# Order tables from other durations, and the stacking of the keys issued from ScalarE's queue

## The chip, the cores and the metric

The kernel runs on one core of a Trainium2 chip. The metric is the time of one execution on the device in microseconds (us); the median of the runs counts. The core has five engines with a program each: TensorE (PE in the profile, its weight loads PEld), VectorE (DVE), ScalarE (ACT), GpSimd (POOL) and SyncE (SP), which here does nothing but issue DMAs. They meet at semaphores.

## The reference, cut to what matters

Two layers on `x` (4 batches of 1024 tokens, 256 wide) with a context of 77 tokens. The first is a self-attention with 16 heads of width 16 under a causal mask and a mask by blocks of 64 tokens, then a cross-attention to the context, then a feed-forward part; the second is a wider cross-attention to the same context with a layernorm.

```python
# layer 0
x = layernorm(tgt, n1_g, n1_b)
tgt = tgt + block_sparse_self_attn(x, qkv_w, ...)      # causal softmax, 16 heads of width 16
x = layernorm(tgt, n2_g, n2_b)
tgt = tgt + mha_cross(x, memory, ca_in_w, ...)         # 77 context tokens
x = layernorm(tgt, n3_g, n3_b)
tgt = tgt + relu(x @ ff_w1.T + ff_b1) @ ff_w2.T + ff_b2
# layer 1
out = softmax((Q Wq + bq)(K Wk + bk).T / sqrt(64), masked) (V Wv + bv) @ Wo + bo + Q
return layernorm(out) * ln_g + ln_b
```

## The kernel before, in words

After a setup (weights, operands made of the context, which blocks are kept; 158 us) the kernel has five regions: one that does the self-attention ("heads") of batch 0 alone, a loop of three turns that does the rest of batch b ("post": cross-attention, feed-forward, layer 1) beside the heads of batch b+1, and one that does the post part of the last batch alone. Post works in 8 tiles of 128 tokens.

Heads begin with 8 tiles of x: load (LOAD), layernorm (LN1, NLN1), transpose (LT1). Four of them make a half of 512 tokens, for which TensorE makes queries (QKV, i = 0 and 1), keys (i = 2 and 3) and values (i = 4 to 7). Queries and keys are split into three bf16 parts (HI on ScalarE, RE on VectorE, MI on ScalarE, LO on VectorE; lines 1359 to 1367 and 1251 to 1262). Each of these tiles has a place in a ring of two (`parts`), so the cast HI of a tile waits until the spill of the tile two before it has landed. SPILL (line 915) writes the three parts of a tile to a scratch in DRAM, STACK (line 922) reads them back in four DMAs that place the parts of one head on the partitions of `QS` (queries) or `KS` (keys). A half thus has 4 spills and 4 stack entries of four DMAs each, two for queries and two for keys.

With both in place TensorE makes the MAX tiles (line 989, with the causal mask added on the diagonal at line 991), which VectorE reduces (line 1292): the row maxima of four heads at a time. The MAX tiles of the first four tiles of queries need the first half's stacks, the others both halves'. They are turned into a row of `QS` (ROWS, lines 934 and 936), and then scores, exponentials and the product with the values run (SCT, PV).

Which operation follows which on an engine is not written by hand. `tile_ops` (line 103) lists each operation with its engine, a duration in us, what it needs, and for a DMA a second number, `lands`: how long after its issue its data is there. `LAND` (line 98) is the delay from an engine to a reader on another. `tile_orders` (line 241) is a list scheduler that takes these numbers: always the operation that can start first by the table, at a tie the one with the longest way to the end. The result is one order per engine, which each engine then follows strictly: an operation that waits holds all that stand behind it. The times of the table appear nowhere else; a wrong number makes a less suitable order, never another result. All DMAs of the kernel are issued from SP's queue.

Of the kernel before, what the change touches and what calls it, by code (L numbers as in the profile page):

```python
# [44 lines left out]
G = 4  # L45
# [52 lines left out]
LAND = {"pe": 0.3, "act": 0.18, "dve": 0.1, "pool": 0.15, "sp": 0.0}  # L98
# [4 lines left out]
def tile_ops(post, heads):  # L103
# [15 lines left out]
    def op(eng, name, t, i, us, *after, lands=0.0):  # L119
        ops[eng, name, t, i] = (us, lands, after)  # L120
# [4 lines left out]
    def norm(name, t, reader, *after):  # L125
        op("dve", name, t, 0, 1.05, ("dve", "N" + name, t - 1, 0), *after)
        op("pool", name, t, 0, 0.85, ("dve", name, t, 0))
        op("dve", "N" + name, t, 0, 0.41, ("pool", name, t, 0), ("pe", reader, t - 1, 0))
# [5 lines left out]
    def cross(k, t, query, us, *loads):  # L134
        for c in range(BANKS):
            op("pe", "SC" + k, t, c, us, query, ("pe", "SC" + k, t, c - 1), *loads)
            op("dve", "MX" + k, t, c, 0.47, ("pe", "SC" + k, t, c))
            op("act", "EX" + k, t, c, 0.87, ("dve", "MX" + k, t, c), ("act", "EX" + k, t, c - 1), *each("pe", "PT" + k, t - 1, 3))
        for i in range(2):
            op("dve", "NM" + k, t, i, 1.8, ("act", "EX" + k, t, 2 * i + 1))  # L140
        for i in range(3):
            op("pe", "PT" + k, t, i, 0.43 if i < 2 else 0.22, ("dve", "NM" + k, t, min(i, 1)), ("pe", "PT" + k, t, i - 1))
            op("act", "PT" + k, t, i, 0.52 if i < 2 else 0.31, ("pe", "PT" + k, t, i))
        packed = each("act", "PT" + k, t, 3)
        if k == "0":
            op("pe", "PV0", t, 0, 1.65, ("sp", "LDV0", 0, 0), *packed)
            op("act", "PV0", t, 0, 0.31, ("pe", "PV0", t, 0), ("pe", "CO0", t - 1, 0))
            op("pe", "CO0", t, 0, 0.86, ("act", "PV0", t, 0))
            op("pool", "BO0", t, 0, 0.75, ("dve", "NSAO", t, 0))
            norm("CO0", t, "LT3", ("pe", "CO0", t, 0), ("pool", "BO0", t, 0))  # L150
        else:
            op("pe", "CO1", t, 0, 4.28, ("sp", "LDW1", 0, 0), *packed)
            norm("CO1", t, None, ("pe", "CO1", t, 0))

    def maxima(g, *after):
        before = g - 1
        for m, (_, part, i, hd, per, w) in enumerate(MAX_TILES):
            needs = [("sp", "STACK", hf, x) for hf in range(1 if i < 4 else 2) for x in range(4) if g == 0]
# [3 lines left out]
            op("dve", "MAX", g, m, 0.12 + per * w / 960, ("pe", "MAX", g, m), ("dve", "PARTS", before, 0))  # L162
        op("dve", "PARTS", g, 0, 0.55, *each("dve", "MAX", g, NMT), ("pe", "ROWS", before, 0))
        op("pe", "ROWS", g, 0, 0.1, ("dve", "PARTS", g, 0))
        op("act", "ROWS", g, 0, 0.2, ("pe", "ROWS", g, 0), ("sp", "ROWS", before, 0))
        op("sp", "ROWS", g, 0, 2.7, ("act", "ROWS", g, 0), lands=2.0)
# [9 lines left out]
    for t in range(TT if post else 0):  # L176
        pair = t // 2
        turn("ATT", t, 0.31, [("pe", "SAO", t - 1, 0)])
        op("pe", "SAO", t, 0, 0.86, ("act", "ATT", t, 0))
        norm("SAO", t, "LT2", ("pe", "SAO", t, 0), ("pool", "XB", t, 0))  # L180
        turn("LT2", t, 0.8, [("pe", "CAQ", t - 1, 0)], ("dve", "NSAO", t, 0))
        op("pe", "CAQ", t, 0, 0.86, ("act", "LT2", t, 0))
        op("act", "CAQ", t, 0, 0.6, ("pe", "CAQ", t, 0), *each("pe", "SC0", t - 1, BANKS))
        cross("0", t, ("act", "CAQ", t, 0), 0.52, ("sp", "LDK0", 0, 0))
        op("pool", "BF2", t, 0, 0.75, ("dve", "NCO0", t, 0))
        turn("LT3", t, 0.8, each("pe", "FF1", pair - 1, 4), ("dve", "NCO0", t, 0))
        if t % 2:
            for i in range(4):
                op("pe", "FF1", pair, i, 1.71, ("act", "LT3", t - 1, 0), ("act", "LT3", t, 0))
                op("act", "FF1", pair, i, 0.8, ("pe", "FF1", pair, i), ("pe", "FF2", t - 3, 0), ("pe", "FF2", t - 2, 0), ("pool", "MASK", 0, 0))  # L190
        op("pe", "FF2", t, 0, 3.42, *each("act", "FF1", pair, 4))
        op("dve", "FF2", t, 0, 0.42, ("pe", "FF2", t, 0), ("pool", "BF2", t, 0))
        turn("XT4", t, 0.31, each("pe", "SC1", t - 1, BANKS), ("dve", "FF2", t, 0))
        cross("1", t, ("act", "XT4", t, 0), 1.16, ("sp", "LDA1", 0, 0), ("pool", "MASK", 0, 0))
        op("pool", "FIN", t, 0, 1.45, ("dve", "NCO1", t, 0))
        op("sp", "STORE", t, 0, 0.5, ("pool", "FIN", t, 0), ("sp", "LDX", t - 2, 0), lands=2.5)
        if heads:
            op("sp", "LDX", t, 0, 0.5, ("sp", "STORE", t, 0))
    if heads:
        for g in range(NG):  # L200
            maxima(g, ("sp", "ZERO", 0, 0))
        for k in range(NG * NS):
# [8 lines left out]
            op("pe", "PV", k, 0, 0.2 + n * 0.0017, *each("act", "SCT", k, G), ("pe", "PV", k - 1, 0), *fresh)  # L211
            if s in HALF_END:
                op("act", "OEV", w, 0, 0.52, ("pe", "PV", k, 0), ("pe", "OUT", w - 1, 0), ("dve", "NLN1", TT - 1, 0))
# [1224 lines left out]
```

## Time and profile before

| | us |
|---|---|
| median of 3 runs | 1817.69 (1816.02 to 1820.03) |
| the profiled execution | 1810.2 |
| its span | 1808.5 |
| first region (heads alone) | 158 to 371.5 |
| three turns of the loop | 371.5 to 774.8, to 1177.6, to 1580.4 |
| last region (post alone) | 1580.4 to 1808.5 |

Times in the rows are in us from the start of the span, mean durations of single instructions in ns. An instruction's line is that of the kernel before. In the lists by time, a number in brackets is how long the engine stood idle before the instruction, with what ended that. In the rows by stretch, each engine has its busy time with the number of its instructions, and behind them stand the clock that TensorE was granted (1.00 is full), the mean busy share of the 16 DMA engines and the bytes they moved per time. SPq is SP's instruction queue, where the time given is that of the issue.

### The profile page before, as it was taken

What the parts mean: (1) busy time and instruction counts of PE and PEld (TensorE: products, weight loads), DVE (VectorE), ACT (ScalarE), POOL (GpSimd) and SP (SyncE); (2) the same over time, 40 slices, a digit from 0 to 9 for tenths busy, and PEclk for the clock granted to TensorE, in tenths of its full rate; (3) what the DMA queues carried; (4) which work ended last, traced back from release to release, by engine and by line L of the source; (5) the groups of instructions that cost most, each with busy time, mean ns of one, the idle gap of its engine ahead of it and who ended that gap; (6) DMA issues with size and microseconds to landing.
All of it is one profiled execution on the core that took longest, in us unless ns stands there. A gap on an engine that the chain in (4) does not pass through costs nothing. (4 is left out here: it accounts for less than half of the span.)

```text
span 1808.5 us, 29226 instructions
## 1 busy us (share of the span) xinstructions
PE 1581.4 (87%) x9790; PEld 1080.2 (60%) x9866; DVE 1018.6 (56%) x2083; ACT 945.9 (52%) x2807; POOL 249.0 (14%) x441
## 2 busy tenths in 40 slices
PE   7767378867999999968999999968999999889998
PEld 5555134345776575536776575546775575478886
DVE  3444476445667646355766646355766747265534
ACT  3533146645636645645545655646545654665643
POOL 2011000031110010141110010141110010141111
PEclk9887689988999999979999999979999999989999
DMA  6353700036400000036400000056200000020000
GB/s 201 145 210 80 133 2 2 2 114 124 81 2 8 7 8 13 20 123 120 76 7 2 7 13 7 20 149 124 46 8 2 7 13 7 23 79 1 7 7 12
DMA packets 63734, 91.00 MB, mean 50 GB/s; under 512 B 8533, under 2 KB 57738, under 8 KB 60730
## 3 DMA queue, kind: packets, MB, share of 16 engines
q1 hardware_dynamic: 63586, 89.08, 19.1%
q8 instruction: 86, 1.41, 0.3%
q14 instruction: 62, 0.51, 0.1%
HBM read 57.34 MB, written 31.65 MB: 49 GB/s over the span
## 5 line engine op out<-in xcount | busy, mean ns | idle before, releaser
L1292 DVE TENSOR_REDUCE mxp<-bank 128x1 f32<-128x512 f32 (+3 forms) x608 | 359.1, 656 | 94.3 <-PE bank L991 81.9
L1165 ACT ACTIVATE U<-bank 128x512 f32<-128x512 f32 (+3 forms) x768 | 324.2, 499 | 152.6 <-PE bank L1032 127.2
L1222 ACT ACTIVATE prob<-bank,neg 128x77 f32<-128x77 f32 x1024 | 243.9, 351 | 74.8 <-DVE neg L1342 72.6
L989 PE MATMUL bank<-KS,QS 128*128 128x512 bf16 (+3 forms) x740 | 196.8, 337 | 64.5 <-DMA KS<-scr_parts 46.1
L1029 PE MATMUL bank<-QS,KS 128*128 128x512 bf16 (+3 forms) x720 | 194.8, 329 | 11.7 <-DMA QS<-scr_mrow 4.2
L1285 DVE TENSOR_TENSOR cur<-bank,cur 128x256 f32<-128x256 f32 x128 | 54.1, 423 | 247.3 <-PE bank L1002 241.5
L1231 ACT COPY probT<-bank 128x512 f32<-128x512 f32 (+1 forms) x192 | 90.2, 529 | 189.0 <-PE bank L1093 188.7
L964 POOL TENSOR_SCALAR norms<-norms 128x1 f32<-128x1 f32 x120 | 28.2, 235 | 1041.8 <-DVE norms L1281 1041.2
L1045 PE MATMUL bank<-U,V 128*17 128x512 f32 (+3 forms) x1536 | 161.5, 494 | 4.2 <-ACT U L1165 2.3
L1342 DVE TENSOR_REDUCE neg<-bank 128x4 f32<-128x308 f32 x256 | 119.3, 474 | 77.3 <-PE bank L1002 76.3
L989 PEld LDWEIGHTS bank<-KS,QS 128*128 128x128 bf16 x768 | 76.2, 102 | 144.3 <-issue 70.5
L1002 PE MATMUL bank<-A,x4T 128*128 128x308 f32 x512 | 153.5, 426 | 8.1 <-ACT prob L1222 8.1
L1029 PEld LDWEIGHTS bank<-QS,KS 128*128 128x128 bf16 x768 | 70.2, 98 | 138.2 <-issue 83.5
L1002 PE MATMUL bank<-VW,probT 128*128 128x256 f32 x640 | 144.5, 381 | 1.4 <-ACT probT L1231 1.0
L1002 PEld LDWEIGHTS bank<-VW,probT 128*128 128x128 f32 x640 | 119.7, 190 | 18.6 <-issue 1.7
L1351 DVE TENSOR_REDUCE sum<-prob 128x8 f32<-128x616 f32 x128 | 101.1, 790 | 40.4 <-ACT prob L1222 39.3
L1124 PE MATMUL bank<-x3T,wf 128*128 128x256 f32 x512 | 117.3, 381 | 0.0
L1002 PE MATMUL bank<-wf,hid 128*128 128x256 f32 x512 | 116.5, 381 | 0.0
L1002 PEld LDWEIGHTS bank<-A,x4T 128*128 128x128 f32 x512 | 89.7, 191 | 37.6 <-issue 10.3
L1032 PE MATMUL bank<-identb,mask 128*128 128x128 bf16 x512 | 101.9, 221 | 6.1 <-DMA QS<-scr_mrow 5.0
L1353 DVE TENSOR_TENSOR prob<-prob,rec 128x616 f32<-128x616 f32 x128 | 104.0, 812 | 4.4
L991 PE MATMUL bank<-mask,identb 128*128 128x128 bf16 x512 | 104.0, 231 | 0.9 <-DVE mxp L1292 0.4
(166 smaller groups left out, 2352.6 us busy)
## 6 DMA issues: line engine op xcount, KB each, us to landing
scr_parts<-U SPq DMA_DIRECT2D x32, 384.0 KB, 3.4
QS<-scr_parts SPq DMA_DIRECT2D x32, 256.0 KB, 6.0
KS<-scr_parts SPq DMA_DIRECT2D x32, 256.0 KB, 5.4
scr_VW<-c_VW SPq DMA_DIRECT2D x4, 1280.0 KB
VW<-scr_VW SPq DMA_DIRECT2D x4, 1280.0 KB, 11.8
scr_A<-c_A SPq DMA_DIRECT2D x4, 1232.0 KB
A<-scr_A SPq DMA_DIRECT2D x4, 1232.0 KB
QS<-scr_parts SPq DMA_DIRECT2D x32, 128.0 KB, 5.6
```

The costliest lines, as they stand in the source:

```text
L989: last = pe.matmul(o[:, c:c + w], QS[:, h, i * P:(i + 1) * P], KS[:, h, k0:k0 + w], start=True, stop=not diag)
L991: last = pe.matmul(o[:, c + w - P:c + w], identb[:], mask[:], start=False, stop=True)
L1002: last = pe.matmul(o, l, r, start=i == 0, stop=i == len(pairs) - 1)
L1029: last = pe.matmul(o[:, n0:HALF], KS[:, g * G + i, j * P:(j + 1) * P], QS[:, g * G + i, hf * HALF + n0:(hf + 1) * HALF], start=True, stop= ...
L1032: last = pe.matmul(o[:, n0:n0 + P], mask[:], identb[:], start=False, stop=True)
L1045: last = pe.matmul(o_ps[w % O_BANKS][32 * hd:32 * hd + VC, n0:HALF], V[:, j, g * G + hd, :], probs[:, t % 2, hd, n0:HALF], start=j == 0, s ...
L1124: last = pe.matmul(o[:, f % 2 * 2 * P:(f % 2 + 1) * 2 * P], wf1[:, kk, f * P:(f + 1) * P], x3T[:, kk, :], start=kk == 0, stop=kk == KD - 1)
L1165: act.activation(probs[:, t % 2, i, n0:HALF], o[:, n0:HALF], ACT.Exp).then_inc(free, 1)
L1222: last = act.activation(prob[k][:, h * M:(h + 1) * M], o[:, r * M:(r + 1) * M], ACT.Exp, bias=neg16[:, k, h:h + 1])
L1292: dve.reduce_max(mxp[:, part, hd:hd + per, tile], o[:, 0:per * w].rearrange("p (h n) -> p h n", h=per), AX.X).then_inc(free, 1)
L1342: dve.tensor_reduce(neg16[:, int(s[2]), 4 * i:4 * i + 4], o[:, 0:BC].rearrange("p (h m) -> p h m", m=M), AX.X, ALU.max, negate=True).then_ ...
L1353: dve.tensor_tensor(x, x, rec16[:, 0:half].unsqueeze(2).broadcast_to([P, half, M]), ALU.mult).then_inc(p_ready, 1)
```

## The change

It has two parts. The table of `tile_ops` gets other durations: most entries change by some hundredths of a us, the DMA entries by more. And the stack entries of the keys (i = 2 and 3) become operations of ScalarE: its program waits for the spill and issues the four DMAs from its own queue. SPILL and the stack entries of the queries stay on SP. No computing instruction is added, removed or resized; the order of all engines is made anew from the table.

```diff
-LAND = {"pe": 0.3, "act": 0.18, "dve": 0.1, "pool": 0.15, "sp": 0.0}
+LAND = {"pe": 0.36, "act": 0.15, "dve": 0.12, "pool": 0.1, "sp": 0.0}
...
-        op("dve", name, t, 0, 1.05, ("dve", "N" + name, t - 1, 0), *after)
+        op("dve", name, t, 0, 0.56 if name == "LN1" else 1.02, ("dve", "N" + name, t - 1, 0), *after)
...
-            op("dve", "MX" + k, t, c, 0.47, ("pe", "SC" + k, t, c))
-            op("act", "EX" + k, t, c, 0.87, ("dve", "MX" + k, t, c), ("act", "EX" + k, t, c - 1), *each("pe", "PT" + k, t - 1, 3))
+            op("dve", "MX" + k, t, c, 0.39, ("pe", "SC" + k, t, c))
+            op("act", "EX" + k, t, c, 0.83, ("dve", "MX" + k, t, c), ("act", "EX" + k, t, c - 1), *each("pe", "PT" + k, t - 1, 3))
...
-            needs = [("sp", "STACK", hf, x) for hf in range(1 if i < 4 else 2) for x in range(4) if g == 0]
+            needs = [(q, "STACK", hf, x) for hf in range(1 if i < 4 else 2) for x in range(4) for q in ("sp", "act") if g == 0]
...
-            op("dve", "MAX", g, m, 0.12 + per * w / 960, ("pe", "MAX", g, m), ("dve", "PARTS", before, 0))
+            op("dve", "MAX", g, m, 0.067 + per * w / 960, ("pe", "MAX", g, m), ("dve", "PARTS", before, 0))
...
-        turn("LT2", t, 0.8, [("pe", "CAQ", t - 1, 0)], ("dve", "NSAO", t, 0))
+        turn("LT2", t, 0.69, [("pe", "CAQ", t - 1, 0)], ("dve", "NSAO", t, 0))
...
-                op("act", "SCT", k, hd, 0.09 + n / 1200, ("pe", "SCT", k, hd), *prepared)
+                op("act", "SCT", k, hd, 0.055 + n / 1200, ("pe", "SCT", k, hd), *prepared)
...
-            op("sp", "LOAD", t, 0, 0.5, ("dve", "NLN1", t - 2, 0), lands=2.0)
+            op("sp", "LOAD", t, 0, 0.45, ("dve", "NLN1", t - 2, 0), lands=3.0)
...
-            op("act", "HI", hf, i, 0.56, (eng, "QKV", hf, i), ("sp", "SPILL", *two_before))
-            op("dve", "RE", hf, i, 0.72, ("act", "HI", hf, i))
+            op("act", "HI", hf, i, 0.52, (eng, "QKV", hf, i), ("sp", "SPILL", *two_before))
+            op("dve", "RE", hf, i, 0.6, ("act", "HI", hf, i))
...
-            op("sp", "SPILL", hf, i, 0.5, ("dve", "LO", hf, i), lands=2.5)
-            op("sp", "STACK", hf, i, 1.6, ("sp", "SPILL", hf, i), lands=2.5)
+            op("sp", "SPILL", hf, i, 0.4, ("dve", "LO", hf, i), lands=2.6)
+            op("sp" if i < 2 else "act", "STACK", hf, i, 2.55, ("sp", "SPILL", hf, i), lands=5.2)
...
                         elif name == "STACK":
-
-                            x, f = i // 2, i % 2
-                            dst, runs = ((QS, Q_RUNS), (KS, K_RUNS))[x]
                             sp.wait_ge(spilled[n % 2], 16 * (n // 2 + 1))
-                            for slot, part, run in runs:
-                                sp.dma_start(dst[slot * DH:(slot + run) * DH, f * 8:(f + 1) * 8, t * HALF:(t + 1) * HALF],
+                            for slot, part, run in Q_RUNS:
+                                sp.dma_start(QS[slot * DH:(slot + run) * DH, i % 2 * 8:(i % 2 + 1) * 8, t * HALF:(t + 1) * HALF],
                                              scr["parts"][n, part:part + run].rearrange("s (r h) t -> (s r) h t", r=DH)).then_inc(stacked[t], 16)
...
+                        elif s == "STACK":
+
+                            act.wait_ge(spilled[n % 2], 16 * (n // 2 + 1))
+                            for slot, part, run in K_RUNS:
+                                act.dma_start(KS[slot * DH:(slot + run) * DH, i % 2 * 8:(i % 2 + 1) * 8, t * HALF:(t + 1) * HALF],
+                                              scr["parts"][n, part:part + run].rearrange("s (r h) t -> (s r) h t", r=DH)).then_inc(stacked[t], 16)
```

The entries of the table left out above change in the same manner: copies on ScalarE 0.31 to 0.28 and 0.52 to 0.48, products on TensorE 0.86 to 0.77 (one to 0.89), 3.42 to 3.35 and 4.28 to 4.21, stores and small steps by 0.05 to 0.15 either way.

## Rows read from the trace of the kernel before

**Rows 1.** The page: busy time, share of the span and instructions of each engine.

```profile
PE 1581.4 (87%) x9790; PEld 1080.2 (60%) x9866; DVE 1018.6 (56%) x2083; ACT 945.9 (52%) x2807; POOL 249.0 (14%) x441
```

**Rows 2.** Busy time by stage: first region, first turn, last region; count of instructions behind.

```profile
158.00:371.50 213.50, 156.82 (x1112) 74.13 (x1127) 110.41 (x201) 102.08 (x240) 0.11 (x1) 0.87 0.25 46
371.50:774.80 403.30, 365.65 (x2320) 248.11 (x2340) 237.40 (x488) 221.75 (x656) 57.99 (x106) 0.96 0.18 42
...
1580.40:1808.50 228.10, 213.52 (x1200) 175.69 (x1200) 121.51 (x264) 118.58 (x408) 50.67 (x89) 0.96 0.06 22
```

**Rows 3.** Who waited for whom, whole span: total, times, longest.

```profile
PE bank L989 <- DMA KS<-scr_parts: 46.1, 5, 19.6
```

**Rows 4.** TensorE in order of time, first turn: start, duration, idle before and releaser.

```profile
433.78 0.29 PE L989 MATMUL bank<-KS,QS 128*128 128x128 bf16 x1 [6.17 <-DMA KS<-scr_parts]
...
435.25 1.98 PE L1073 MATMUL bank<-x2T,wcq 128*128 128x128 f32 x8
...
460.28 1.05 PE L1073 MATMUL bank<-x2T,wcq 128*128 128x128 f32 x8
```

**Rows 5.** ScalarE in order of time, first turn, around the two stackings of keys.

```profile
437.32 0.63 ACT L1209 ACTIVATE q0T<-bank,bcq 128x128 f32<-128x128 f32 x2 [9.18 <-PE bank L1073]
...
466.19 1.35 ACT L1231 COPY probT<-bank 128x512 f32<-128x512 f32 x3 [4.12 <-PE bank L1093]
```

**Rows 6.** SP's queue in order of time, first region and first turn.

```profile
170.79 1.13 SPq L915 DMA_DIRECT2D scr_parts<-U  x2
178.18 5.08 SPq L922 DMA_DIRECT2D KS<-scr_parts  x8
183.30 1.12 SPq L915 DMA_DIRECT2D scr_parts<-U  x2
190.87 5.07 SPq L922 DMA_DIRECT2D QS<-scr_parts  x8
...
417.33 0.97 SPq L915 DMA_DIRECT2D scr_parts<-U  x2
420.72 2.49 SPq L922 DMA_DIRECT2D KS<-scr_parts  x4
423.43 0.42 SPq L909 DMA_DIRECT2D U<-in_x  x1
```

**Rows 7.** Busy time by stretch, first region; the last three columns: clock, DMA share, GB/s.

```profile
162.00:216.00 54.00, 21.90 (x84) 13.32 (x83) 16.76 (x27) 14.28 (x32) 0.00 (x0) 0.74 0.92 175
...
178.00:180.00 2.00, 2.00 (x7) 1.02 (x6) 1.09 (x2) 1.00 (x2) 0.00 (x0) 1.00 0.26 72
180.00:190.00 10.00, 2.41 (x8) 1.03 (x6) 2.28 (x4) 2.72 (x7) 0.00 (x0) 0.72 1.12 199
190.00:192.00 2.00, 1.56 (x13) 1.44 (x14) 0.40 (x1) 1.06 (x2) 0.00 (x0) 0.50 0.44 154
...
204.00:206.00 2.00, 0.00 (x0) 0.00 (x0) 0.00 (x0) 0.00 (x0) 0.00 (x0) 0.50 0.20 47
```

**Rows 8.** Instructions on the scratch of the parts: issue time in ns, time to landing.

```profile
L922 SPq DMA_DIRECT2D KS<-scr_parts x64: 549/607/1530, 178.2 to 1272.1; - x64
...
DMA to landing us min/median/max: 2.5/5.3/8.6
```

**Rows 9.** Busy time by stretch in the first turn: the stall, behind it, the rest.

```profile
427.60:433.80 6.20, 0.03 (x2) 0.02 (x2) 3.34 (x8) 0.54 (x2) 1.52 (x3) 0.71 0.76 120
433.80:437.00 3.20, 3.20 (x20) 3.08 (x21) 1.33 (x2) 0.00 (x0) 0.00 (x0) 0.50 0.00 0
...
437.00:774.80 337.80, 320.01 (x2098) 215.59 (x2116) 201.26 (x405) 189.95 (x557) 35.70 (x66) 0.99 0.10 22
```

**Rows 10.** VectorE in order of time, first turn.

```profile
388.24 0.43 DVE L1278 BATCH_NORM_STATS2 norms<-U 128x6 f32<-128x256 f32 x1 [5.38 <-DMA U<-in_x]
...
505.01 6.06 DVE L1292 TENSOR_REDUCE mxp<-bank 128x1 f32<-128x512 f32 x10
```

More of the change, by code:

```diff
@@ L161, in maxima @@
             op("pe", "MAX", g, m, (per * w + per * P * (part == 0)) / 2400, *needs, *after)
-            op("dve", "MAX", g, m, 0.12 + per * w / 960, ("pe", "MAX", g, m), ("dve", "PARTS", before, 0))
-        op("dve", "PARTS", g, 0, 0.55, *each("dve", "MAX", g, NMT), ("pe", "ROWS", before, 0))
-        op("pe", "ROWS", g, 0, 0.1, ("dve", "PARTS", g, 0))
+            op("dve", "MAX", g, m, 0.067 + per * w / 960, ("pe", "MAX", g, m), ("dve", "PARTS", before, 0))
+        op("dve", "PARTS", g, 0, 0.65, *each("dve", "MAX", g, NMT), ("pe", "ROWS", before, 0))
+        op("pe", "ROWS", g, 0, 0.17, ("dve", "PARTS", g, 0))
         op("act", "ROWS", g, 0, 0.2, ("pe", "ROWS", g, 0), ("sp", "ROWS", before, 0))
-        op("sp", "ROWS", g, 0, 2.7, ("act", "ROWS", g, 0), lands=2.0)
+        op("sp", "ROWS", g, 0, 2.2, ("act", "ROWS", g, 0), lands=2.0)
     if post:
@@ L177, in tile_ops @@
         pair = t // 2
-        turn("ATT", t, 0.31, [("pe", "SAO", t - 1, 0)])
-        op("pe", "SAO", t, 0, 0.86, ("act", "ATT", t, 0))
+        turn("ATT", t, 0.28, [("pe", "SAO", t - 1, 0)])
+        op("pe", "SAO", t, 0, 0.77, ("act", "ATT", t, 0))
         norm("SAO", t, "LT2", ("pe", "SAO", t, 0), ("pool", "XB", t, 0))
-        turn("LT2", t, 0.8, [("pe", "CAQ", t - 1, 0)], ("dve", "NSAO", t, 0))
-        op("pe", "CAQ", t, 0, 0.86, ("act", "LT2", t, 0))
-        op("act", "CAQ", t, 0, 0.6, ("pe", "CAQ", t, 0), *each("pe", "SC0", t - 1, BANKS))
+        turn("LT2", t, 0.69, [("pe", "CAQ", t - 1, 0)], ("dve", "NSAO", t, 0))
+        op("pe", "CAQ", t, 0, 0.89, ("act", "LT2", t, 0))
+        op("act", "CAQ", t, 0, 0.51, ("pe", "CAQ", t, 0), *each("pe", "SC0", t - 1, BANKS))
         cross("0", t, ("act", "CAQ", t, 0), 0.52, ("sp", "LDK0", 0, 0))
         op("pool", "BF2", t, 0, 0.75, ("dve", "NCO0", t, 0))
-        turn("LT3", t, 0.8, each("pe", "FF1", pair - 1, 4), ("dve", "NCO0", t, 0))
+        turn("LT3", t, 0.69, each("pe", "FF1", pair - 1, 4), ("dve", "NCO0", t, 0))
         if t % 2:
@@ L220, in tile_ops @@
         if post:
-            op("sp", "LOAD", t, 0, 0.5, ("dve", "NLN1", t - 2, 0), lands=2.0)
+            op("sp", "LOAD", t, 0, 0.45, ("dve", "NLN1", t - 2, 0), lands=3.0)
             norm("LN1", t, "LT1", ("sp", "LOAD", t, 0))
-        turn("LT1", t, 0.8, each("pe", "QKV", hf - 1, 8), ("dve", "NLN1", t, 0))
+        turn("LT1", t, 0.69, each("pe", "QKV", hf - 1, 8), ("dve", "NLN1", t, 0))
         for i in range(8 if t % 4 == 3 else 0):
@@ L226, in tile_ops @@
             if i >= 4:
-                op("act", "QKV", hf, i, 0.31, ("pe", "QKV", hf, i))
+                op("act", "QKV", hf, i, 0.3, ("pe", "QKV", hf, i))
                 continue
```

34 lines of the change are left out of this document (17 added, 17 removed).

## Prediction

> **What bounds the kernel now.** I read the page first, then the busy time by stage, then who waited for whom, then the instructions in order of time around the longest waits. TensorE is busy 87% of the span [rows 1]. By stage the first region (attention heads of batch 0 alone) has 213.5 - 156.8 = 56.7 us without a matmul, each turn of the loop about 403.3 - 365.7 = 37.7 (three such rows, the others within 3 us), the last region 228.1 - 213.5 = 14.6 [rows 2]. So the loop is bound by TensorE except at its start. Of a turn's idle time 337.8 - 320.0 = 17.8 us lie behind 437 us, in many small pieces [rows 9], and some 20 us in the first 65 us of the turn, where one engine waits for another.
>
> The longest single wait of TensorE there has one cause that this change speaks of. Matmuls of line 989 (the MAX tiles) wait five times for the transfers that stack the keys, 46.1 us in all [rows 3]: once in each turn (6.17 us in the first [rows 4], less than 0.7 us from it in the other two) and twice in the first region. TensorE takes its jobs in the order of the table, so what stands behind the MAX tile is held up too: the query product of line 1073, for which ScalarE has prepared the operand, runs only at 435.25 [rows 4]; ScalarE, which evacuates its result at 437.32, has had nothing to do for 9.18 us, since 428.1 [rows 5]. The stall also lowers the clock: it stands at 0.50 in the 3.2 us after the stall and at 1.00 after that [rows 9]. That is 1.2 GHz instead of 2.4, and the same product takes 1.98 us there and 1.05 at 460 us [rows 4].
>
> **Why the table puts the MAX tile there.** From the table before, counted from the first spill of keys: 0.5 + 2.5 us for the spill, two stack entries of 1.6, 2.5 to land, 8.7 us. That spill was issued at 417.33 [rows 6], so the table believes the keys are in place at 426.0. The trace says 433.78, 16.45 us [rows 4, 6]. The new table has 0.4 + 2.6 + 2 x 2.55 + 5.2 = 13.3 us. The entries agree with the trace: one of the four DMAs of an entry takes 0.607 us to issue (2.4 for an entry), and transfers on this scratch land 5.3 us after their issue in the median, the shorter spills among them [rows 8].
>
> **The change part by part.**
>
> 1. *The wait for the keys in the loop.* The new table believes in the keys 13.3 - 8.7 = 4.6 us later, so up to 4.6 us of other TensorE jobs (query product, transposes of the next half, output projections) come ahead of the first MAX tile. Least gain: 0, if nothing is ready. Most: the whole wait, 6.17. I take 4.6, as one such product was ready at 428 us. What is late next is the rest, 16.45 - 13.3 = 3.2 us by the table's own error, so a wait of some 2 us stays. The slow clock behind the stall costs 0.93 us on the product and about half of the 1.47 us that the MAX tiles took from 433.78 to 435.25, 1.7 together [rows 4]; with a short stall left I take half, 0.8. Per turn: -5.4.
>
> 2. *Issuing the keys' DMAs from ACT's queue.* In each region 4 entries x 4 DMAs x 0.607 = 9.7 us move from SP's queue to ScalarE's own stream, 4.9 for each half of the tokens. ACT is busy 221.8 of 403.3 us in a turn [rows 2], so this is no bound by sum; it matters what stands behind. Queued behind are the evacuations and exponentials that TensorE's next jobs need. In the first half 9.18 us of ACT idle time follow, in the second 4.12 us precede the next copy [rows 5]. So I take 0 for the first half and 4.9 - 4.1 = 0.8 for the second. ScalarE also waits for the spill to land. The table says 3.0 us after its issue, the loop shows 420.72 - 417.33 = 3.4 [rows 6]: 0.4 a half, 0.8 together. No DMA issue on ACT's queue is in the trace, so the cost of one is bounded by SP's shortest and longest, 0.549 and 1.530 us [rows 8], that is 4.4 to 12.2 a half; the median is of 64 issues of the same transfers, so I take it. Per turn: +1.6 (bounds 0 and about 9, when no idle time covers the issue).
>
> 3. *What SP's queue gains.* Less work in front of the spills, the loads of x and the stores. In the loop the load of x issued at 423.43 stood between the two stack entries [rows 6]; it can go some 2 us earlier. TensorE was held by the MAX tile then, so this is worth 0 by itself and supports part 1.
>
> 4. *The first region.* Here SP's queue is in the way: the key stacks occupy it from 178.18 for 5.08 us and the next query spills go out at 183.30, right behind [rows 6]. They land only by 190.87, 7.6 us later. But the DMA engines are busy 0.92 of the time from 162 to 216 us [rows 7]; earlier issue moves no byte faster. Only the pauses can go: shares of 0.26, 0.44 and 0.20 in three stretches of 2 us, against about 1.1 in between [rows 7]. They are the time between the landing of a spill and the first packets of its stack. With the query spill beside the key stacks instead of behind them the middle one closes, 2 x (1.1 - 0.44) / 1.1 = 1.2 us. All three would be 4.3. On the other side the stack entry on ACT stands among the casts that make the next spill's data, at most 4.9 us. I take -1.2 (from -4.3 to +4.9).
>
> A rule of the Trainium skill speaks against this part. What the row shows first: the DMA share of 0.92 [rows 7], with one queue. The page "DMA: Bandwidth & Descriptors", section "Issuing engines are not separate DMA queues", says that DMAs started from several engines run on the same 16 DMA engines and that a second issuing engine saves only the time to issue. By that rule this part is worth 0 and the sum below comes out 1.2 us higher; no run here has two queues yet.
>
> 5. *The other durations.* They change no instruction, only the order. Most are measured closer: ten reductions of a MAX tile take 6.06 us back to back [rows 10], 0.606 each; the table had 0.12 + 512/960 = 0.653 and gets 0.600. Loads of x get 3.0 us instead of 2.0, which lets SC0's maxima pass ahead of a load's statistics; VectorE waits 5.38 us there in the first turn [rows 10]. These can give up to 5 us a turn or lose as much by a less lucky order in the 17.8 idle us behind 437 us. I have no row that favours a sign: 0, bounds -5 and +5 a turn. The last region has no stacking and 14.6 idle us, 0 with bounds of 2.
>
> **Sum.** Per turn -5.4 + 1.6 = -3.8, three turns -11.4, first region -1.2, together -12.6 us. The profiled execution has a span of 1808.5 us and took 1810.2; its sum is 1797.6. The median of the runs is 1817.69, 7.5 us above the profiled one; differences carry over, so I forecast 1817.7 - 12.6 = 1805.1.
>
> **The rivals.**
>
> - *More than the sum.* The whole wait for the keys goes with its slow clock (6.2 + 1.7), the wait for the load of x too (5.4), ACT's issue costs its 1.6: -11.7 a turn, -35.1 in three, and all three pauses of the first region -4.3: 1778. For it: these waits are heads of line, the other engines are idle behind them. Against: the new table still believes in the keys 3.2 us too early.
> - *The order is filled with nothing.* Of 4.6 us only 2.0 find ready work and the clock stays low: -2.0 + 1.6 = -0.4 a turn, with -1.2 from the first region 1815.3. The change then does not do what it says. For it: VectorE too does little in the stall, 3.3 of 6.2 us [rows 9].
> - *ScalarE blocks (slower).* A spill of keys that goes out while the query stacks still move lands late: in the first region 178.18 - 170.79 = 7.4 us after its issue [rows 6], where the table says 3.0. If the new order draws the key spill that close to the query stacks in the loop, ACT sits 4.4 us in the wait and 4.9 in the issue, 9.3 us a half. The 9.18 idle us of the first half are then used up and nothing is left for the fill; the second half lacks 9.3 - 4.1 = 5.2: +5.3 a turn, +15.9, and +4.4 in the first region, where ACT has to make the next spill: 1838. It decides from a landing of about 7 us in the loop, where there is 3.4 now. For it: ACT takes its work in order, so one late landing holds everything behind it.
>
> **How the numbers follow.** Forecast 0.42 (its own range 1796 to 1812), more 0.20, filled with nothing 0.15, ScalarE blocks 0.23. A measurement of this kernel tells 0.2% from no change, 1814.1 to 1821.3. Faster 0.42 + 0.20 = 0.62, same 0.15, slower 0.23. Leaving out the far half of the first and last rival gives 1779 to 1834; bounds of 5 us a turn on the order lie within.
>
> **What would show it.** Right: the wait of line 989 for the keys in the loop falls from 6.2 to about 2 us, the query product runs at 1.05 us, ACT's idle time after the stacking shrinks by about 5 us, TensorE's idle time per turn goes from 37.7 to about 34. In the first region the query spills of the second half go out before the key stacks are through, and the last key stacks are issued some 1 us before 204.33. Wrong: ACT idle for microseconds ahead of the stack entries (third rival), or as much TensorE idle time with another releaser (second). It would be wrong altogether if the new order shifted the MAX tiles of the second half so late that the heads' work runs alone for longer at a turn's end.

## The result and the profile after

| | before | after |
|---|---|---|
| median, four runs each on one chip | 1818.86 us (1816.02 to 1820.42) | 1790.88 us (1787.95 to 1792.96) |
| ratio, with its 95% interval | 1 | 0.9847 (0.9826 to 0.9867) |
| the profiled execution, its span | 1810.2, 1808.5 | 1791.83, 1790.1 |

The kernel became 28 us faster by the medians. The forecast was 12.6 us, so the gain is more than twice the sum. The time of 1790.9 us lies outside the forecast's own range (1796 to 1812), and within the wide one (1779 to 1834) only because that reaches far towards a rival. The profiled executions differ by only 18.4 us, because that of before was one of the quicker ones.

The page, first part, of the changed kernel, and under it its busy time by stage (columns as in [rows 2]; first region, three turns, last region):

```profile
PE 1585.5 (89%) x9866; PEld 1080.6 (60%) x9866; DVE 1018.4 (57%) x2083; ACT 941.1 (53%) x2807; POOL 254.5 (14%) x441
```

```profile
156.10:370.80 214.70, 161.09 (x1128) 74.97 (x1127) 109.89 (x200) 102.31 (x240) 0.20 (x1) 0.86 0.25 46
370.80:766.90 396.10, 366.74 (x2340) 248.92 (x2339) 237.52 (x488) 220.37 (x656) 59.91 (x106) 0.97 0.18 43
766.90:1163.50 396.60, 364.62 (x2340) 247.53 (x2340) 237.00 (x488) 220.19 (x656) 59.55 (x106) 0.97 0.18 43
1163.50:1559.20 395.70, 366.84 (x2340) 248.53 (x2340) 237.10 (x488) 219.98 (x656) 59.24 (x106) 0.96 0.18 43
1559.20:1790.10 230.90, 213.62 (x1200) 175.69 (x1200) 121.68 (x264) 118.18 (x408) 50.55 (x89) 0.96 0.06 22
```

The stages tell where the time came from. A turn is 396.1 us in the mean of three, against 403.0. TensorE stands idle 30.1 us of it and is busy the rest, 366.1 in the mean. The 37 us of before are too many: its trace lacks 20 matmul records in each turn (2320 in [rows 2], 2340 here), and their time counts as idle. A second profile of that kernel that has them all shows 34.8 us idle and 371.4 busy. So some 5 us of a turn's gain are idle time. The same matmuls also take less time, at a higher clock: the mean granted clock is 0.936 in eleven runs of the kernel before and 0.943 in the four of the changed one. The first region has not become shorter (214.7, before 213.5), and the last is 3 us longer (230.9, before 228.1). So all of the gain that these two profiles show is in the loop, but for 2 us of the setup, which the change doesn't touch.

Who waited for whom in the changed kernel; the first line answers to [rows 3] (its line 986 is 989 of before), the other two are new and belong together:

```profile
PE bank L986 <- DMA KS<-scr_parts: 25.0, 2, 18.4
...
ACT hid L1237 <- issue: 22.3, 3, 7.5
...
PE bank L999 <- ACT hid L1237: 12.3, 3, 4.2
```

The MAX tiles wait for the keys twice instead of five times: the two are in the first region, and in the loop that wait is gone. In its place ScalarE stands still for about 7.4 us once in each turn ahead of `hid`, its evacuation of the feed-forward's first product, and TensorE waits some 4.1 us for that. What ScalarE does there is shown by its instructions in order of time, first turn; ACTq is its instruction queue, where the time is that of the issue:

```profile
419.39 2.54 ACTq L1256 DMA_DIRECT2D KS<-scr_parts  x4
422.11 0.97 ACT L1219 ACTIVATE prob<-bank,neg 128x77 f32<-128x77 f32 x4 [6.05 <-PE bank L994]
...
446.13 0.84 ACT L1237 ACTIVATE hid<-bank,bf 128x256 f32<-128x256 f32 x2
451.65 2.53 ACTq L1256 DMA_DIRECT2D KS<-scr_parts  x4
454.28 0.47 ACT L1237 ACTIVATE hid<-bank,bf 128x256 f32<-128x256 f32 x1 [7.31 <-issue]
454.56 0.55 ACTq L1256 DMA_DIRECT2D KS<-scr_parts  x1
```

ScalarE ends an evacuation at 446.97, waits for the spill until 451.65 and issues four DMAs until 454.18. The evacuations behind them, which TensorE needs, come only then. Why the spill is late is seen in SP's queue, same turn (the first row holds four spills, two at its start and two at its end):

```profile
412.32 24.42 SPq L915 DMA_DIRECT2D scr_parts<-U  x4
438.52 5.62 SPq L919 DMA_DIRECT2D QS<-scr_parts  x8
444.18 1.13 SPq L915 DMA_DIRECT2D scr_parts<-U  x2
```

The spills of the keys go out at 444.18, right behind the eight DMAs of the query stacks. ScalarE's wait for the first of them ends 451.65 - 444.18 = 7.5 us later, where the table says 3.0 (0.4 + 2.6). On the whole scratch the spills land 6.7 us after their issue in the median of the changed kernel, against 3.4 before.

Last, the MAX tiles in the stretch from 380 to 520 us of the changed kernel:

```profile
L986 PE MATMUL bank<-KS,QS x48: 219/379/418, 483.6 to 513.7; 128*128 128x512 bf16 x24, 128*128 128x128 bf16 x8, 128*128 128x256 bf16 x8, 128*128 128x384 bf16 x8
```

The first MAX tile starts at 483.6, 112.8 us into the turn; before it was 433.78, 62.3 us into it [rows 4]. It has not moved back by the few us of the table's correction: the scheduler has put all MAX tiles behind the query and key products of the second half. So the stretch of [rows 9] is filled with other work, and the query product of 431.31 runs at the full clock:

```profile
431.31 1.05 PE L1070 MATMUL bank<-x2T,wcq 128*128 128x128 f32 x8
...
456.10 5.38 PE L999 MATMUL bank<-wf,hid 128*128 128x256 f32 x16 [3.98 <-ACT hid L1237]
```

### The profile page after: what moved, and what is told of

Read it like the earlier page. It is cut to its first block and busy times, and to the rows that moved or that the text cites. A ratio compares the mean times of both kernels' runs of the same rounds, so it can differ in the third digit from the quotient of the medians.

```text
span 1790.1 us, 29302 instructions
## 1 busy us (share of the span) xinstructions
PE 1585.5 (89%) x9866; PEld 1080.6 (60%) x9866; DVE 1018.4 (57%) x2083; ACT 941.1 (53%) x2807; POOL 254.5 (14%) x441
## 5 line engine op out<-in xcount | busy, mean ns | idle before, releaser
L1026 PE MATMUL bank<-QS,KS 128*128 128x512 bf16 (+3 forms) x768 | 204.4, 334 | 11.2 <-DMA QS<-scr_mrow 8.3
L999 PE MATMUL bank<-wf,hid 128*128 128x256 f32 x512 | 124.2, 399 | 12.3 <-ACT hid L1237 12.3
L999 PEld LDWEIGHTS bank<-wf,hid 128*128 128x128 f32 x512 | 100.8, 201 | 28.6 <-issue 13.9
L999 PEld LDWEIGHTS bank<-A,x4T 128*128 128x128 f32 x512 | 89.3, 190 | 30.2 <-issue 10.5
L1121 PEld LDWEIGHTS bank<-x3T,wf 128*128 128x128 f32 x512 | 95.7, 190 | 13.8 <-issue 0.5
```

Of the source, the lines that this page charges most:

```text
L999: last = pe.matmul(o, l, r, start=i == 0, stop=i == len(pairs) - 1)
L1026: last = pe.matmul(o[:, n0:HALF], KS[:, g * G + i, j * P:(j + 1) * P], QS[:, g * G + i, hf * HALF + n0:(hf + 1) * HALF], start=True, stop= ...
L1121: last = pe.matmul(o[:, f % 2 * 2 * P:(f % 2 + 1) * 2 * P], wf1[:, kk, f * P:(f + 1) * P], x3T[:, kk, :], start=kk == 0, stop=kk == KD - 1)
```

## The experiments

The kernels below the line of after were compared in five rounds each with the kernel before on the same chip; "turn" is the mean of the three turns in its profile, with TensorE's mean idle time in the first 65 us of a turn and in the rest. A star marks a trace that lacks 20 or 21 matmul records in each turn. That makes the idle time of the rest too high by some 1.5 us: table alone and the last row of the table have the same order in the loop, with 12.4 and 13.9.

| kernel | median, us | ratio (95%) | turn | idle, first 65 / rest |
|---|---|---|---|---|
| before | 1818.86 | 1 | 403.0 | 19.9 / 17.3* |
| before, second profile, one run | 1825.58 | | 406.2 | 19.3 / 15.5 |
| after | 1790.88 | 0.9847 (0.9826 to 0.9867) | 396.1 | 14.0 / 16.1 |
| table alone | 1762.52 | 0.9716 (0.9693 to 0.9738) | 386.6 | 11.3 / 12.4 |
| queue alone | 1800.15 | 0.9926 (0.9900 to 0.9952) | 400.9 | 14.0 / 18.5 |
| spill and stack entries alone | 1785.73 | 0.9843 (0.9819 to 0.9867) | 396.1 | 13.9 / 15.5 |
| those and the other DMA entries | 1794.07 | 0.9873 (0.9848 to 0.9897) | 395.4 | 12.3 / 19.5* |
| those, the other DMA and VectorE's entries | 1805.49 | 0.9937 (0.9916 to 0.9959) | 398.9 | 11.8 / 18.0 |
| computing entries alone | 1804.46 | 0.9942 (0.9921 to 0.9964) | 401.5 | 20.4 / 14.9 |
| table alone, 4% off, a | 1774.78 | 0.9776 (0.9745 to 0.9807) | 390.1 | 11.8 / 13.3 |
| table alone, 4% off, b | 1775.27 | 0.9786 (0.9761 to 0.9810) | 389.8 | 11.1 / 14.3 |
| after, landing of key spills 7.0 | 1782.92 | 0.9812 (0.9786 to 0.9837) | 393.9 | 14.1 / 14.9* |
| after's orders, SP issues all | 1764.64 | 0.9723 (0.9696 to 0.9751) | 387.2 | 12.3 / 13.5* |
| the same, ScalarE keeps the wait | 1768.55 | 0.9761 (0.9732 to 0.9790) | 389.8 | 11.9 / 14.5* |
| table alone, old one in the last region | 1760.99 | 0.9686 (0.9659 to 0.9713) | 386.5 | 11.8 / 13.9* |

Gains in us below are ratios times 1817.

**How far one profile can be trusted.** The unchanged kernel:

> The kernel before, unchanged, for another profile of it. The profile before had a span of 1808.5 us where the timed runs had a median 7.5 us above. If a turn of the loop takes 403 us here too and the span is near 1808, profiled executions are about 8 us shorter for this kernel; if the span is near 1816, the turns and regions show where executions of the same program differ.

Its time was 1825.58 us with a span of 1823.8, and its turns were 406.7, 405.9 and 406.0 us, against 403.0 in the profile of before. So the same program differs by 0.8% between executions, and a difference of 3 us a turn between two profiles is not read as one of the kernels, unless the medians agree.

**The two parts, each alone.** The new table with all stack entries on SP:

```diff
-            op("sp" if i < 2 else "act", "STACK", hf, i, 2.55, ("sp", "SPILL", hf, i), lands=5.2)
+            op("sp", "STACK", hf, i, 2.55, ("sp", "SPILL", hf, i), lands=5.2)
...
```

> The new durations with all stack entries left on SP's queue. Theory A (the order of the table gains, the queue gives nothing): the wait of the MAX tiles for the keys is gone from the loop as in the changed kernel, ScalarE no longer stands still ahead of the stack entries of the second half (TensorE lost 4.0 us a turn behind that), so the time is that of the changed kernel or up to 12 us less: ratio 0.979 to 0.986. Theory B (the second queue gains, since the spills of the next half no longer stand behind the stacking of the keys): most of the gain is lost, ratio 0.993 to 1.000, and the query spills of the second half go out some 10 us later in each turn than in the changed kernel.

The old table with the key stacks on ScalarE, and the order that it gives:

```diff
-            op("sp", "STACK", hf, i, 1.6, ("sp", "SPILL", hf, i), lands=2.5)
+            op("sp" if i < 2 else "act", "STACK", hf, i, 1.6, ("sp", "SPILL", hf, i), lands=2.5)
...
```

> The old durations (1.6 us and 2.5 us for a stack entry) with the keys' stack entries on ScalarE. Theory A: the MAX tiles still wait for the keys 5 to 7 us a turn, ScalarE waits for spills besides, ratio 0.998 to 1.008. Theory B: the second half's spills go out earlier, ratio 0.985 to 0.993 although the MAX tiles still wait.

The table alone gives 51.6 us, and that is more than the whole change. Its three turns, by stage:

```profile
367.90:752.10 384.20, 361.87 (x2340) 246.23 (x2339) 237.22 (x488) 220.15 (x656) 59.44 (x106) 0.98 0.19 44
752.10:1138.70 386.60, 362.64 (x2340) 246.37 (x2340) 237.29 (x488) 220.11 (x656) 59.35 (x106) 0.97 0.19 44
1138.70:1527.70 389.00, 364.14 (x2340) 247.22 (x2340) 237.69 (x488) 220.20 (x656) 59.00 (x106) 0.97 0.19 44
```

A turn is 9.5 us shorter than in the changed kernel. The queue alone gives 13.4 us with the old table, but with the new one it costs 0.9847 - 0.9716 = 1.3%, 23.8 us. So the two parts do not add up, and the queue part hurts just where the table is right. The late spill is there with the table alone, too. SP's queue in its first turn:

```profile
402.05 5.18 SPq L922 DMA_DIRECT2D QS<-scr_parts  x8
...
408.99 0.96 SPq L915 DMA_DIRECT2D scr_parts<-U  x2
415.99 5.09 SPq L922 DMA_DIRECT2D KS<-scr_parts  x8
```

The key stacks go out 7.0 us after their spills. But SP is the one that waits, and its next job, another spill, goes out only at 428.57. In the kernel with the queue alone the MAX tiles still wait for the keys (3.7 us in the first turn). Its order is not that of before: the first MAX tile comes 70.4 us into the first turn instead of 62.3, behind query products of the second half that came after it before. So its gain is not the queue's alone.

**Which entries of the table.** The old table with only these two lines new, all on SP:

```diff
-            op("sp", "SPILL", hf, i, 0.5, ("dve", "LO", hf, i), lands=2.5)
-            op("sp", "STACK", hf, i, 1.6, ("sp", "SPILL", hf, i), lands=2.5)
+            op("sp", "SPILL", hf, i, 0.4, ("dve", "LO", hf, i), lands=2.6)
+            op("sp", "STACK", hf, i, 2.55, ("sp", "SPILL", hf, i), lands=5.2)
```

> The old table with four numbers new: a spill takes 0.4 and lands after 2.6, a stack entry takes 2.55 and lands after 5.2; all on SP's queue. Theory A1 (the table's error on the keys is what the gain comes from): the wait of the MAX tiles in the loop falls from 6.2 us to under 3, ratio 0.985 to 0.992. Theory A2 (the many small corrections of the computing operations give the gain): ratio 0.996 to 1.004.

The same with the new LAND and the new entries of rows, loads and stores:

```diff
-LAND = {"pe": 0.3, "act": 0.18, "dve": 0.1, "pool": 0.15, "sp": 0.0}
+LAND = {"pe": 0.36, "act": 0.15, "dve": 0.12, "pool": 0.1, "sp": 0.0}
...
-            op("sp", "LOAD", t, 0, 0.5, ("dve", "NLN1", t - 2, 0), lands=2.0)
+            op("sp", "LOAD", t, 0, 0.45, ("dve", "NLN1", t - 2, 0), lands=3.0)
...
```

> The four new numbers of spill and stack entries, and beside them the new delays between engines and the new numbers of the other DMAs (loads, row maxima, stores), with the old durations for everything that computes; all on SP. The four numbers alone gave turns of 396 us, the whole table 387. Theory A2a (delays and DMAs give the further 9 us a turn): turns of 385 to 390 us, ratio 0.971 to 0.978. Theory A2b (the durations of the computing operations give them): turns of 394 to 398 us, ratio 0.981 to 0.988.

The counterpart of that one: the new durations of all computing operations, with the DMA entries and LAND of the old table.

```diff
-            op("dve", "MX" + k, t, c, 0.47, ("pe", "SC" + k, t, c))
+            op("dve", "MX" + k, t, c, 0.39, ("pe", "SC" + k, t, c))
...
             op("sp", "STACK", hf, i, 1.6, ("sp", "SPILL", hf, i), lands=2.5)
```

> The counterpart of the kernel with new DMA rows: only the durations of the computing operations are new, the rows of the spills, stacks, loads, stores and the delays from engine to engine stay old, and the key stacks stay on SP. Theory A (the two halves of the table act at different places: the stack rows in the first 65 us of a turn, the computing rows in the rest, and add up): new stack rows gave 6.9 us a turn (403.0 to 396.1), the whole table 16.4, so the computing rows alone give about 9.5 a turn, turns of 393 to 394, and 1814 - 3 x 9.5 + 3 (last region) = 1786 to 1792; the MAX tiles still wait for the keys in the loop. Theory B (they only work together, since a right order behind the keys is spoilt by the stall): turns of 399 or more, 1805 or more. Theory C (the order just got luckier, nothing to do with the numbers being right): no figure, anything from 1780 to 1820.

And the kernel with the new DMA entries, with VectorE's computing entries new as well:

```diff
-            op("dve", "MAX", g, m, 0.12 + per * w / 960, ("pe", "MAX", g, m), ("dve", "PARTS", before, 0))
+            op("dve", "MAX", g, m, 0.067 + per * w / 960, ("pe", "MAX", g, m), ("dve", "PARTS", before, 0))
...
```

> The kernel with the new DMA rows and delays (turns of 395.4, 1794 us), and of the computing durations those of VectorE alone new (the reductions of the MAX tiles, the maxima of the cross-attention, the layernorm's steps, the split of queries and keys). Theory A1 (VectorE's entries carry the gain, as they were off most, by 8 to 47%): turns of 387 to 389, 1764 to 1772. Theory A2 (ScalarE's and TensorE's entries do): turns stay at 394 to 397, 1788 to 1800. In between, both.

The spill and stack entries give 28.5 us by themselves. In that kernel the first MAX tile finds its keys:

```profile
436.42 0.22 PE L989 MATMUL bank<-KS,QS 128*128 128x128 bf16 x1
```

It starts 68.6 us into the first turn, only 6.3 later than before, and without a wait; the query product and all query and key products of the second half stand ahead of it now. The other two turns have no wait for the keys either. The other DMA entries add nothing to the 28.5 us (23.1 with them, and the intervals overlap). The computing entries alone give 10.5 us, with turns of over 399 us, as the theory had it by which the halves only work together. Together with the DMA entries they give 51.6, and the sum of 23.1 and 10.5 is 18 us short of that. Part of why they need each other is seen on TensorE in the kernel with the computing entries alone, first turn:

```profile
429.15 0.29 PE L989 MATMUL bank<-KS,QS 128*128 128x128 bf16 x1 [11.26 <-DMA KS<-scr_parts]
```

With shorter durations, and the old belief about the keys, the stall is 11.26 us instead of the 6.17 of [rows 4] (10.91 and 11.95 in the other turns). TensorE's idle time in the first 65 us is as much as before, 20.4, and in the rest 14.9, little less than the 15.5 of the full trace of before. Only the whole table brings the rest down to 12.4; which waits go by that was not followed up. VectorE's entries without the others' were expected to help or to do nothing; they cost 11.6 us against the kernel without them (0.9937 to 0.9873). This kernel also shows that the late place of the MAX tiles is not what pays: they start 111.5 us into its first turn, as late as in the changed kernel, and it takes 1805 us. A table that is right in part is not half way between.

**Luck or right numbers.** A list scheduler can draw a good order by accident. Two kernels have the new table on SP with each computing duration off by a fixed amount of up to 4% (b has 6 for the factor 2):

```diff
+        if eng != "sp":
+            us *= 1 + 0.04 * ((sum(map(ord, eng + name)) * 37 * 2 % 17) / 8 - 1)
         ops[eng, name, t, i] = (us, lands, after)
```

> The new table with all stacks on SP (1762.5 us before), but each computing operation's duration is off by a fixed amount between -4% and +4%, by its engine and name. Theory A (the measured durations themselves give the gain, each error costs): the old entries were off by 2 to 20%, so 4% gives a part back: turns of 387 to 392, 1763 to 1780. Theory C (any set of durations draws a lot, and the new table drew a good one): turns anywhere between 384 and 397, and the two shifted tables differ from one another by more than 5 us a turn. Theory D (the order doesn't depend on a few per cent): the same within 0.3%, 1757 to 1768.

> As the other shifted table, with other amounts between -4% and +4%. Theory A: turns of 387 to 392, 1763 to 1780, close to the other. Theory C: anywhere between 384 and 397 a turn, over 5 us a turn from the other. Theory D: 1757 to 1768.

Both lose some 11 to 13 us of the 51.6 and agree within 0.5 us, in the time and in the turn, as the theory had it by which each error costs. So errors of this size cost a fifth to a quarter of the gain, and the draw between two such tables is small. Two draws do not make a distribution; that the right table is the best one is not shown.

**Why the queue part costs.** First the order: the changed kernel's orders of all computing engines kept as they are, and the key stacks put into SP's queue at the time at which the plan had them on ScalarE.

```diff
+    moved = [("act", *k) for k in orders["act"] if k[0] == "STACK"]
+    orders["act"] = [k for k in orders["act"] if k[0] != "STACK"]
+    orders["sp"] = [k[1:] for k in sorted([("sp", *k) for k in orders["sp"]] + moved, key=lambda k: begin[k])]
     return orders, max(end.values())
```

> All orders of TensorE, VectorE, ScalarE and GpSimd as in the changed kernel, but the keys' stack entries taken out of ScalarE's order and issued by SP at the same place in time. Theory A (ScalarE's wait and issue are the whole cost): ratio 0.970 to 0.976, as with the table alone. Theory B (the order made with the entries on ScalarE is the worse one): ratio 0.981 to 0.987, as with the change.

With a turn of 387.2 us this is level with the table alone, though TensorE, VectorE, ScalarE and GpSimd compute in the changed kernel's order. So the order is not at fault. What costs is what this edit takes away: ScalarE's wait, its issue and, with the issue, the second queue. The second queue itself shows in no wait: the first turn's key spills land after 7.1 and 7.5 us with it and after 7.2 and 6.5 without, and no MAX tile of the loop waits for keys in either kernel.

As the order is the same, the two traces can be laid side by side. Where TensorE waited 3.98 us for `hid` in the changed kernel and then took 5.38 us for the product behind it, it now has no wait and this:

```profile
448.72 3.62 PE L1006 MATMUL bank<-wf,hid 128*128 128x256 f32 x16
```

The granted clock is 0.67 in the stretch of the slower product (456.1 to 461.3) and 1.00 in that of the faster one (448.7 to 452.2). In the other two turns it is 6.31 and 6.33 us against 3.62. So of the 8.9 us a turn between the two kernels, 4.1 are TensorE's wait at this place and 2.4 the slower product behind it. In the first half of the first turn ScalarE's exponential behind the first key stack comes 51.3 us into the turn instead of 48.5. The next kernel keeps the wait and leaves the issue to SP:

```diff
-    orders["act"] = [k for k in orders["act"] if k[0] != "STACK"]
...
+                        elif s == "STACK":
+                            act.wait_ge(spilled[n % 2], 16 * (n // 2 + 1))
```

> As the kernel with the changed kernel's orders and the key stacks issued by SP (1764.6 us, turns of 387), but ScalarE keeps the changed kernel's wait for the spill at the stack entry's place; it only issues nothing. Against the changed kernel (1790.9, turns of 396) this takes the 16 DMA issues away, against the other it adds the waits. Theory A (the wait for a spill that lands 7.5 us after its issue is the cost): turns of 394 to 396, 1785 to 1792. Theory B (the issue is the cost, some 2.5 us for an entry in a stream that stands ahead of TensorE's next operands): turns of 387 to 389, 1765 to 1770. Theory C (half each): about 391, 1777.

ScalarE in order of time, where the changed kernel had 7.31 us:

```profile
442.62 0.84 ACT L1243 ACTIVATE hid<-bank,bf 128x256 f32<-128x256 f32 x2
447.44 1.57 ACT L1243 ACTIVATE hid<-bank,bf 128x256 f32<-128x256 f32 x4 [3.98 <-DMA scr_parts<-U]
```

The wait alone costs 2.6 us a turn (389.8 to 387.2; 0.9761 to 0.9723 is 6.9 us in the whole), the issue on ScalarE, on top of the wait, the other 6.3 (396.1 to 389.8; 15.6 us in the whole). The intervals of the wait's kernel and of the one without it overlap, and 2.6 us are within what two profiles of one kernel differ by, so the wait alone is not told from nothing; the step to the issue is clear of that. TensorE's wait for `hid` says the same: 12.3 us in three turns in the changed kernel, 2.8 with the wait alone, none with neither. The opposite edit leaves the issue where it is and tells the table how late the key spills are:

```diff
-            op("sp", "SPILL", hf, i, 0.4, ("dve", "LO", hf, i), lands=2.6)
+            op("sp", "SPILL", hf, i, 0.4, ("dve", "LO", hf, i), lands=2.6 if i < 2 else 7.0)
```

> The changed kernel, with one number of its table new: a spill of keys lands after 7.0 us (measured 7.1 and 7.5 in its first turn) instead of 2.6. Theory A (the queue costs because ScalarE stands in the wait for a spill that the table believes landed): ScalarE's 7.3 us without work ahead of the feed-forward's evacuations fall under 4, TensorE's wait of 4.0 us a turn behind it goes, a turn takes 386 to 392 us, ratio 0.972 to 0.979. Theory B (the issue itself on ScalarE, or the order that comes of it, costs): a turn stays at 394 to 398 us, ratio 0.982 to 0.988.

It gives back 2.2 us a turn (6.4 in the whole by the ratios), about the size of the wait; but the intervals overlap, and the order is made anew from that number, so this is no price of the wait by itself. ScalarE there, second half of the first turn:

```profile
445.50 0.47 ACT L1237 ACTIVATE hid<-bank,bf 128x256 f32<-128x256 f32 x1 [0.73 <-PE bank L1121]
445.56 0.56 ACTq L1256 DMA_DIRECT2D KS<-scr_parts  x1
446.15 1.94 ACTq L1256 DMA_DIRECT2D KS<-scr_parts  x3
448.19 1.61 ACT L1237 ACTIVATE hid<-bank,bf 128x256 f32<-128x256 f32 x4 [1.85 <-issue]
449.90 0.55 ACTq L1256 DMA_DIRECT2D KS<-scr_parts  x1
450.48 1.94 ACTq L1256 DMA_DIRECT2D KS<-scr_parts  x3
452.52 0.38 ACT L1200 ACTIVATE o0T<-bank 128x256 f32<-128x256 f32 x1 [2.04 <-issue]
```

No wait for the spill is left, TensorE no longer waits for `hid`, and each entry still holds ScalarE for about 2 us. The first MAX tile tells the same sum: it comes 102.6, 104.9 and 106.5 us into the three turns with the table alone, 106.3, 109.4 and 107.6 with the wait, 110.4, 110.0 and 112.1 without it but with the issue, 112.8, 115.0 and 114.5 in the changed kernel. By there the changed kernel is 9.4 us behind the table alone in the mean, which is the whole loss.

**The last region.** The table alone, with the old one for the region without heads:

```diff
-    ops = tile_ops(post, heads)
+    ops, LAND = (tile_ops_new(post, heads), LAND_NEW) if heads else (tile_ops_old(post, heads), LAND_OLD)
```

> The table alone (all stack entries on SP), but the last region, which has no heads, ordered by the old table. With the new table that region takes 231 us where it took 228 before. If its order is what costs: 228 us there and some 3 us less in all than the table alone, ratio 0.969 to 0.971. If the 3 us are chance between executions: 231 us again, or a ratio of 0.972.

Its last region is 228.0 us against 231.1 with the new order. But the new order took 228.2 and 228.4 in two other profiles, and the old order 225.1 to 228.1 in four. So the new table costs some 2.5 us here, a little less than the spread of executions. With 1760.99 us it is the fastest kernel of all, by little over the table alone, whose interval it overlaps; it beats the kernels before and after the change by far. A version with the key stacks issued from GpSimd wasn't tried.

## Why the prediction was right and wrong

The sign, the loop as the place, and the wait of the MAX tiles as the stall were right. In the sum of 12.6 us three terms missed: two gains were put too low, by 12.3 and 23.1 us, and one cost, by 19.0. That the time still came within 15 us of the forecast is luck, since these errors have opposite signs. The terms one by one:

- **Part 1, the wait for the keys, was mis-sized.** 5.4 us a turn, 16.2 in three, was forecast; the spill and stack entries alone gave 28.5 us, 6.9 a turn by the profiles. The part assumed that up to 4.6 us of work is drawn ahead, with a wait of 2 us left, and put the clock at 0.8. With these entries alone the first MAX tile does start only 6.3 us later, yet the wait goes altogether, as whole products of the second half come ahead of it: a list scheduler does not shift by its correction, it chooses anew. TensorE's idle time in a turn falls by 5.4 us (34.8 in the full trace of before, 29.4), and its busy time by 4.7 (371.4 to 366.7). That execution of before took 7 us more than the median, so the 4.7 are an upper figure; the mean granted clock of the timed runs went from 0.936 to 0.942. Where the part looked, the clock went as it said: the query product takes 1.05 us instead of 1.98. In the changed kernel the MAX tiles passed 50 us back, which these entries' gain did not need.
- **Part 5, the other durations, is the step that failed most.** It was put at 0 with bounds of 5 us a turn, and their sign was called open. The rest of the table gave another 23.1 us (51.6 less 28.5), and a turn went from 396.1 to 386.6: 9.5 us, outside the bounds. The computing entries alone are worth 10.5, so most of it appears only where the key entries are right too; through which waits stays open. The row that I drew on, reductions of 0.606 us where the table had 0.653 [rows 10], was one of many entries that were too long; I weighed them one by one and asked what each moves, where they act together. The wait for a load of x, which the part hoped to shorten, stayed: five times, 21.8 us in all, the longest 4.9, where before it was six times and 19.3 us.
- **Part 2, the issue on ScalarE, failed too**, in the other direction. 1.6 us a turn was forecast, with bounds 0 and 9; it costs 9.5 by the profiles (23.8 us in three turns by the ratios, 7.9 a turn). The cover that I named for the first half, 9.18 us of idle ScalarE [rows 5], was idle because TensorE stood at the MAX tile. Part 1 removes that stall; what idle time ScalarE has there now, 3.65 us where SP issues, grows to 6.05 with its own wait and issue. The part also priced no lower clock behind a stall of its own making, and that is 2.4 us a turn. And the landing of 3.4 us, taken from a spill that left 4.9 us after the last issue of the query stacks, did not hold for one that leaves right behind them.
- **Part 3** (SP's queue) was worth nothing in this sum: the kernel in which SP issues all, in the same order, is the faster one. With the old table, however, the queue alone gained 13.4 us. TensorE's idle time in the first 65 us falls to 14.0 there, its total wait for the keys from 46.1 to 37.7, and VectorE's wait for loads of x from 19.3 to 8.4. How much of that is the queue's and how much that of the other order was not separated.
- **Part 4, the first region**, was put at -1.2 and gave nothing that can be seen. The last key stacks go out 45.1 us into the region instead of 46.3, as the part said, but the pause that it wanted to close is still there, and the DMA share of the whole stretch is the same, 0.91 against the 0.92 of [rows 7]:

```profile
162.00:216.00 54.00, 24.06 (x99) 14.11 (x98) 16.92 (x28) 12.62 (x29) 0.00 (x0) 0.70 0.91 168
...
188.00:190.00 2.00, 2.00 (x16) 1.75 (x17) 0.69 (x1) 1.14 (x2) 0.00 (x0) 0.50 0.32 107
```

The query spill did not leave beside the key stacks but behind them, at 182.10, 1.4 us after ScalarE's last issue: its cast at 178.05 stands behind the first stack entry and comes after 9.01 us of idle time, ended by the issue. The rule of the Trainium skill, page "DMA: Bandwidth & Descriptors", section "Issuing engines are not separate DMA queues", put this part at 0, and the trace agrees in the DMA share, 0.92 with one queue and 0.91 with two. The region's time can't tell: it lies between 207.4 and 218.6 us in all the kernels, and between 210.8 and 214.7 in the three that issue from ScalarE. The same section calls the time to issue usually small beside the DMA itself. Here four issues take 2.53 us, about half of the 5.2 us in which such a transfer lands in the median.

Of the rivals, "ScalarE blocks" was the mechanism that happened in the loop, from a landing of 7.5 us, where its point of decision was about 7; its price of 5.3 us a turn was too low, and its total came out wrong, since it stood against a gain that no case had in it. "More than the sum" was right that the whole wait for the keys goes; but the wait for the load of x stayed, ScalarE's issue cost far more than its 1.6, and the gain of the whole table is not in it. "Filled with nothing" fell.

## What to carry to other kernels

A planner's table is worth measuring anew as a whole: its entries act together, and a table with more right rows can be worse than one with fewer (1805 us with VectorE's entries, 1794 without). A DMA issue put into the in-order stream of a computing engine can cost that engine's time at just that place, wait and issue both, and lower TensorE's clock where it stalls for that; here the issue was the larger part. Where idle time is named as the cover of a cost, ask first whether the same change removes what makes that engine idle.

## What the runs showed of the hardware

- One DMA issue on ScalarE's queue takes as long as on SP's: 0.626 us in the median of 64 (0.546 to 0.737), against the 0.607 of [rows 8]. The activations ahead of the entry in ScalarE's program run on, and even start, beside the issue: in the changed kernel four DMAs were issued from 425.15 to 427.67 us, and activations that stand ahead of them started at 425.31, 425.99, 426.26 and 426.46. Those behind the entry start only after the four: 2.0 us late in the lines above.
- A small transfer pays for what was issued shortly ahead of it: the spill of 3.4 us [rows 6] had left 4.9 us after the last stack DMA, and one that left right behind eight of them took 7.5 us. It need not be the same queue: the query spill that left SP's queue at 182.10 in the changed kernel, 1.4 us behind eight stack DMAs from ScalarE's, was waited for until 188.47, 6.4 us.
- A stall of TensorE costs more than itself: behind the wait of some 4 us for `hid` the product of 3.62 us took 5.38 to 6.33, at a granted clock of 0.67 in its stretch of the first turn.
